# A two-layer decoder on one core: products with V in pieces, a new order of the group, and three changes at stage borders

**Profile.** How to read it: one execution, slowest core, us unless ns; L and a number is a source line. 1 busy time by engine, 2 the same in 40 slices (tenths; PEclk the granted TensorE clock), 3 DMA queues, 4 the chain that set the end, 5 groups by cost and what they waited for, 6 DMA issues and landing times. The chain is left out here.

```text
span 3035.9 us, 48875 instructions
## 1 busy us (share of the span) xinstructions
PE 2590.0 (85%) x14958; PEld 2098.7 (69%) x14958; DVE 1747.8 (58%) x3811; ACT 1242.9 (41%) x2877; POOL 387.8 (13%) x278
## 2 busy tenths in 40 slices
PE   6889888849999999999999999138888888888786
PEld 4666566549888888888888887125666666666664
DVE  1222233245666666666666664655776877867764
ACT  2333222225444444444444441124464554654542
POOL 0000000122101111111111110011211212112110
PEclk9999999879999999999999999569889889898896
DMA  5222222002222222222222223400000000000000
GB/s 148 66 65 65 65 65 59 29 25 56 75 76 78 79 79 76 78 78 79 79 76 78 78 78 81 115 3 10 8 16 16 5 18 16 4 16 7 18 8 7
DMA packets 170851, 157.92 MB, mean 52 GB/s; under 512 B 32866, under 2 KB 164460, under 8 KB 170764
## 3 DMA queue, kind: packets, MB, share of 16 engines
q1 hardware_dynamic: 166668, 153.29, 19.0%
q10 hardware_dynamic: 4096, 3.67, 0.4%
HBM read 82.44 MB, written 7.34 MB: 30 GB/s over the span
## 5 line engine op out<-in xcount | busy, mean ns | idle before, releaser
L899 PE MATMUL experts_bank<-experts_w,experts_slotsT 128*128 128x256 f32 x2048 | 479.0, 379 | 0.5 <-DMA experts_bias<-in_L_ffn_b 0.5
L899 PEld LDWEIGHTS experts_bank<-experts_w,experts_slotsT 128*128 128x128 f32 x2048 | 382.5, 190 | 52.0 <-DMA experts_bias<-in_L_ffn_b 0.9
L1043 DVE SCALAR_TENSOR_TENSOR mixed<-mixed,experts_rescale,experts_bank 112x257 f32<-112x257 f32 x512 | 234.2, 474 | 230.5 <-PE experts_bank L909 230.3
L868 PE MATMUL experts_bank<-experts_phi,x2T 128*112 128x128 f32 x2048 | 251.6, 278 | 46.1 <-DMA experts_phi<-in_L_ffn_phi 32.1
L909 PE MATMUL experts_bank<-experts_y,experts_combineT 128*112 128x257 f32 x1024 | 286.1, 385 | 4.5 <-DMA experts_y<-experts_y_mixed 3.7
L868 PEld LDWEIGHTS experts_bank<-experts_phi,x2T 128*112 128x112 f32 x2048 | 242.0, 181 | 54.6 <-issue 35.0
L879 PE MATMUL experts_bank<-experts_dispatch,X 112*128 112x128 f32 x2048 | 259.9, 278 | 3.9 <-POOL experts_dispatch L1058 3.9
L879 PEld LDWEIGHTS experts_bank<-experts_dispatch,X 112*128 112x128 f32 x2048 | 254.8, 194 | 11.5 <-POOL experts_dispatch L1058 4.2
L1058 POOL TENSOR_TENSOR experts_dispatch<-experts_dispatch,experts_factors 112x1024 f32<-112x1024 f32 x48 | 112.0, 2363 | 1030.5 <-DVE experts_factors L1017 1030.5
L1034 DVE TENSOR_TENSOR experts_y_mixed<-experts_bank,experts_bias 128x512 f32<-128x512 f32 x256 | 176.1, 688 | 112.7 <-PE experts_bank L899 99.6
L923 ACT ACTIVATE experts_slotsT<-experts_bank 128x512 f32<-128x512 f32 x256 | 152.8, 597 | 172.9 <-PE experts_bank L879 172.9
(11 more groups left out here) (310 smaller groups left out, 4415.9 us busy)
## 6 DMA issues: line engine op xcount, KB each, us to landing
experts_y<-experts_y_mixed SPq DMA_DIRECT2D x1024, 64.0 KB, 2.0
experts_w<-in_L_ffn_W SPq DMA_DIRECT2D x16, 1024.0 KB, 5.5
attn_key_scale<-in_x SPq DMA_DIRECT2D x32, 448.0 KB, 8.9
attn_ctx_rows<-in_ctx SPq DMA_DIRECT2D x8, 1500.0 KB
experts_bias<-in_L_ffn_b SPq DMA_DIRECT2D x16, 512.0 KB, 6.2
attn_bias<-in_fside_BxSxS SPq DMA_DIRECT2D x8, 656.2 KB, 19.1
short_ctx_rows<-in_ctx SPq DMA_DIRECT2D x32, 128.0 KB, 2.1
attn_x_in<-in_x SPq DMA_DIRECT2D x8, 448.0 KB, 10.8
```

The costliest lines, as they stand in the source:

```text
L868: last = nc.tensor.matmul(bank[0:S, i * SLOTS:(i + 1) * SLOTS], x2T[:, k, b * S:(b + 1) * S], phi[:, k, :], start=(k == 0), stop=(k == DC ...
L899: last = nc.tensor.matmul(bank[:, i * D:(i + 1) * D], slotsT[:, k, (2 * pair + i) % HELD, n, :], w[:, n, k, :], start=(k == 0), stop=(k == ...
L1043: nc.vector.scalar_tensor_tensor(sums, sums, rescale[:, j:j + 1], outs.banks[j % 2][0:S, 0:D + 1], ALU.mult, ALU.add).then_inc(outs.moved, 1)
```

**Starting point.**

| what | before |
|---|---|
| three timed runs | 3073.91, 3075.57, 3052.38 us |
| profiled execution | 3038.18 us, span 3035.9 us |
| granted TensorE clock over the span | 0.908 |
| busy: TensorE, VectorE, ScalarE, GpSimd | 2590.0, 1747.8, 1242.9, 387.8 us |
| decoder | 1955.15 to 3035.9 us |
| from one group's last `lin` to the next | 2324.12 to 2446.97 us |
| waits of TensorE in seven turns: `probsT`, `xqT`, `catT` on ScalarE | 37.4, 17.3, 17.3 us |

**Task.**

```python
x = _layernorm(x + _L0_attn_ref(x, k, v))                  # attention over 1024 shared keys
x = _layernorm(x + _L0_xattn_ref(x, ctx_1024, ctx_1024, fside_BxSxS2_0, ...))
x = _layernorm(x + _L0_ffn_ref(x, phi, W, b))              # 64 soft experts with 32 slots each
x = _layernorm(x + _L1_attn_ref(x, w, u, rk, rv, rr, ...)) # a recurrence over the tokens, and a channel mix
x = _layernorm(x + _L1_xattn_ref(x, ctx_1024, ctx_1024, mask_B_ik0, Wq, Wk, Wv, Wo))  # 16 heads of 16
x = _layernorm(x + _L1_ffn_ref(x, weight, bias, delta_w, delta_act))  # linear layer, 4-bit blocks of 32

def _L1_xattn_ref(queries, keys, values, valid_lens, Wq, Wk, Wv, Wo):
    ...
    scores = jnp.einsum('bhqe,bhke->bhqk', q, k) / math.sqrt(HD)
    scores = jnp.where(mask[:, None, None, :], jnp.float32(-1000000.0), scores)
    attn = jax.nn.softmax(scores, axis=-1)
    out = jnp.einsum('bhqk,bhke->bhqe', attn, v)
    return out.transpose(0, 2, 1, 3).reshape(...) @ Wo
```

**Modification.** The product with V of a batch is split by its four groups of four heads: three pieces `ah` are issued as steps of their own, each after its transposition, into the bank that the next fill will take, and `av` does the fourth piece and hands the bank over. SHORT_ORDER is a new sequence. The experts' engines no longer wait for the clearing of `mixed`, only VectorE's first addition into it does, and of `y` only the last column is set to one. The block ahead of the decoder works in quarters of 8 batches; ScalarE normalises the first three with a scale and a shift, VectorE the fourth. The decoder's first `x3` load is issued ahead of its weights.

```diff
+    def next_fill(self):
+        return self.banks[self.fills.k % len(self.banks)], self.fills.base + (self.fills.k + 1 + self.per)
...
-            pe.wait_ge(cleared, 3)
+            pe.wait_ge(cleared, 2)
...
                     if j == 0:
                         dve.wait_ge(rescale_ready, c + 1)
+                        if isinstance(c, int) and c == 0:
+                            dve.wait_ge(mixed_cleared, 1)
...
-            nc.gpsimd.memset(y[:, :, :, :], 1.0).then_inc(cleared, 1)
-            nc.gpsimd.memset(mixed[:, :, :], 0.0).then_inc(cleared, 1)
+            nc.gpsimd.memset(y[:, :, :, D], 1.0).then_inc(cleared, 1)
+            nc.gpsimd.memset(mixed[:, :, :], 0.0).then_inc(mixed_cleared, 1)
...
-            for h in range(2):
-                sp.wait_ge(norms[h].ready, HB)
-                sp.dma_start(x3[half(h)].rearrange("b s d -> s b d"), X2[:, half(h), :]).then_inc(stored, 16)
+            for h in range(4):
+                sp.wait_ge(norms[h].ready, QB)
+                sp.dma_start(x3[quarter(h)].rearrange("b s d -> s b d"), X2[:, quarter(h), :]).then_inc(stored, 16)
...
-            make_rstd(nc, act, norms[0], 0)
-            turning.move(act, 0, HC)
-            make_rstd(nc, act, norms[1], 0)
-            turning.move(act, HC, len(jobs))
+            turns = (0, 7, 13, 19)
+            for h in range(3):
+                make_rstd(nc, act, norms[h], 0)
+                act.wait_ge(shifted, h + 1)
+                for b in range(QB):
+                    x = X2[:, h * QB + b, :]
+                    nc.scalar.activation(x, x, ACT.Identity, scale=norms[h].rstd[:, b:b + 1], bias=shift[:, h, b:b + 1]
+                                         ).then_inc(norms[h].ready, 1)
+                turning.move(act, turns[h], turns[h + 1])
+            make_rstd(nc, act, norms[3], 0)
+            turning.move(act, turns[3], len(jobs))
...
+                if h < 3:
+                    dve.wait_ge(norms[h].rstd_ready, 1)
+                    nc.vector.scalar_tensor_tensor(shift[:, h, :], norms[h].moments[:, :, 0], -1.0, norms[h].rstd[:, :],
+                                                   ALU.mult, ALU.mult).then_inc(shifted, 1)
+                if h == 1:
...
-            for h in range(2):
-                normalise(nc, dve, norms[h], 0, X2[:, half(h), :], X2[:, half(h), :])
+            normalise(nc, dve, norms[3], 0, X2[:, quarter(3), :], X2[:, quarter(3), :])
...
-    "R.statA0 R.statA1 R.normA T.keep R.rstdA T.ctx2 T.k1 T.s0 R.xaT0 R.xaT1 T.s1 R.mix0 T.e0 R.mix1 T.k2 R.change0 "
...
+    "R.statA0 R.rstdA R.statA1 T.k1 T.v1 T.ctx2 R.normA T.s0 T.ctx3 R.xaT0 T.load3 T.e0 T.s1 R.xaT1 T.e1 T.keep T.pt0 "
+    "T.e2 R.change0 T.k2 T.e3 R.mix0 R.mix1 T.s2 R.mix2 T.ah0 T.pt1 R.scan_max0 R.kvr0 T.load2 R.scan_max1 T.pt2 T.s3 "
+    "T.e4 R.rec0 R.kvr1 R.kvr2 R.kvr3 R.kvr4 R.kvr5 T.pt3 T.e5 T.ah1 T.e6 T.ah2 R.rec1 T.av0 T.e7 R.rec2 T.k3 T.catT0 "
+    "T.s4 R.exp_decay R.soft_r R.scan_sum0 T.pt4 R.log_sum T.wo0 T.e8 R.scan_sum1 T.statD0 T.pt5 T.e9 T.s5 R.rec3 "
...
+                sp.dma_start(x3_in[:, :, :], x3[0:G].rearrange("b s d -> s b d")).then_inc(x3_loaded, 16)
                 for c in range(DC):
                     for n, tile in (("Wq", xq), ("Wk", xk), ("Wv", xv)):
...
+                def with_values(bank, b, quad):
+                    for i in range(4):
+                        head = head_at(quad, i)
+                        beyond = min(head + 3, head // HP * HP + HP)
+                        last = nc.tensor.matmul(bank[0:S, head * (HD + 1):beyond * (HD + 1)], probsT[:, b % 2, quad, i, :],
+                                                v_rows[:, b % 2, 0, head:beyond, :].rearrange("k h e -> k (h e)"), start=True, stop=True)
+                    return last
...
+                    elif name == "ah":
+                        b, quad = j // (QUADS - 1), j % (QUADS - 1)
+                        bank, empty = to_dve.next_fill()
+                        if quad == 0:
+                            later = max(f"v{b}", f"pt{QUADS * b}", key=lambda part: done(to_act, part, 0))
+                            pe.wait_ge(to_act.moved, done(to_act, later, g))
+                            pe.wait_ge(to_dve.moved, empty)
+                        else:
+                            pe.wait_ge(to_act.moved, done(to_act, f"pt{QUADS * b + quad}", g))
+                        with_values(bank, b, quad)
                     elif name == "av" and SHORT_KEYS:
-                        later = max(f"v{j}", f"pt{4 * j + 3}", key=lambda part: done(to_act, part, 0))
-                        pe.wait_ge(to_act.moved, done(to_act, later, g))
+                        pe.wait_ge(to_act.moved, done(to_act, f"pt{QUADS * j + QUADS - 1}", g))
                         bank, empty = to_dve.fill()
-                        pe.wait_ge(to_dve.moved, empty)
-                        for quad in range(QUADS):
...
-                        last.then_inc(to_dve.full, 1)
+                        with_values(bank, j, QUADS - 1).then_inc(to_dve.full, 1)
```

More of the change, by code:

```diff
@@ L790, in expert_block @@
     phi_loaded, w_loaded = sem("phi_loaded"), sem("w_loaded")
-    cleared = sem("cleared")
+    cleared, mixed_cleared = sem("cleared"), sem("mixed_cleared")
     shifted, dispatch_exp, tops_compared, tops_weighed, factors_ready, dispatch_ready = (sem(n) for n in (
@@ L959, in _ @@
             outs.open(dve)
-            dve.wait_ge(cleared, 3)
+            dve.wait_ge(cleared, 2)
             tt = nc.vector.tensor_tensor
@@ L1144, in change_block @@
     HP = P // HD
-    HB = B // 2
+    QB = B // 4
     LN2 = 0.6931471805599453
@@ L1148, in change_block @@
     inv = su.sbuf("inv", [S, B])
-    norms = [Norm(su, f"_{h}", HB) for h in range(2)]
+    norms = [Norm(su, f"_{h}", QB) for h in range(4)]
+    shift, shifted = su.sbuf("shift", [S, 3, QB]), su.sem("shifted")
     held, stored = su.sem("held"), su.sem("stored")
-    norm_step = Steps(su.sem("norm_step"), 8 + 2 * (HB + HB))
+    norm_step = Steps(su.sem("norm_step"), 8 + 2 * B)
     rows = {n: su.sbuf(f"{n}_rows", [P, DC, D]) for n in ("Wk", "Wv", "Wr", "Wcr")}
@@ L1181, in change_block, with quarter @@
     turning = Turning(nc, ctx, su, ident, jobs)
-    def half(h):
-        return slice(h * HB, h * HB + HB)
+    def quarter(h):
+        return slice(h * QB, h * QB + QB)
     with nc.Block() as block:
@@ L1192, in _ @@
                 sp.dma_start(destination, source).then_inc(loaded, 16)
-            for h in range(2):
-                sp.wait_ge(norms[h].ready, HB)
-                sp.dma_start(x3[half(h)].rearrange("b s d -> s b d"), X2[:, half(h), :]).then_inc(stored, 16)
-            sp.wait_ge(stored, 2 * 16)
+            for h in range(4):
+                sp.wait_ge(norms[h].ready, QB)
+                sp.dma_start(x3[quarter(h)].rearrange("b s d -> s b d"), X2[:, quarter(h), :]).then_inc(stored, 16)
+            sp.wait_ge(stored, 4 * 16)
         @block.tensor
@@ L1232, in _ @@
             norm_step.done(dve, nc.vector.reciprocal(inv[:, :], mixed[:, :, D]))
-            for h in range(2):
-                for b in range(h * HB, h * HB + HB):
+            for h in range(4):
+                for b in range(h * QB, h * QB + QB):
                     norm_step.raised(nc.vector.scalar_tensor_tensor(X2[:, b, :], mixed[:, b, 0:D], inv[:, b:b + 1], X2[:, b, :],
@@ L1237, in _ @@
                 norm_step.settle(dve)
-                take_moments(nc, dve, norms[h], norm_step, lambda engine: engine.sem_inc(held, 1), X2[:, half(h), :])
-                if h == 0:
+                take_moments(nc, dve, norms[h], norm_step, lambda engine: engine.sem_inc(held, 1), X2[:, quarter(h), :])
+                if h < 3:
[3 more added lines that the diff above has]
+                if h == 1:
                     dve.wait_ge(tweaks, 4)
@@ L1539, in where @@
                         return slice(first, first + size) if isinstance(g, int) else bass.ds(first, size)
-                    if name == "statA" and j == 0:
+                    if name == "statA" and j == 0 and isinstance(g, int) and g == 0:
+                        pass
+                    elif name == "statA" and j == 0:
                         sp.wait_ge(to_dve.moved, done(to_dve, "vc1", g - 1))
```

**Predicted.** The prediction took TensorE as the bound where it has work, and waits of other engines elsewhere. 8 + 8 + 9 + 33 = 58 us off 3074 gave about 3015, set to 3010 us, 8 times in 10 between 2955 and 3050.

**Outcome.** Faster: a run takes 0.74% less time than it did.

The changed kernel took 3040.15 us in the median of 20 runs (3033.04 to 3052.27); the kernel before took 3055.54 us in 20 runs beside it (3046.53 to 3077.94). The ratio of the two, from runs beside each other, is 0.9926, with a 95% interval of 0.9907 to 0.9945: about 23 us of 3055 faster. The two medians alone lie 15 us apart. The forecast sum was 58 us.

What follows compares the result with a forecast made beforehand.

Steps and rivals of the forecast that it cites:

- Experts' start: First product of the experts: starts once its first weights have landed, not after the clearing of `mixed`; about 8 us off.
- Block ahead of the decoder: Normalisations before the decoder: ScalarE takes 24 batches, VectorE the last 8, and the last store is halved; about 8 us off.
- the decoder's first load: Decoder's start: the load issued ahead of the weights moves up by 9.4 us, all on the chain of the first group.
- the smaller last store: End of the block ahead of the decoder: a store half as large saves about 4 of 10.4 us.
- VectorE's shorter work: Block ahead of the decoder: 8 batches left at the end save VectorE some 7.8 us, about 3 given back in waits.
- The three borders: Experts' start, block ahead of the decoder and decoder's first load: forecast at 8, 8 and 9 us off.
- The group: Decoder's turns: pieces of the product with V fill TensorE's waits; 4 us off each of seven turns, 5 at the tail.
- The strongest way to the other side: Early pieces and score products delay transpositions VectorE needs: 8 us more per turn, near 3105 us; slower by over 1%: 0.06.
- VectorE's chain stays: Decoder's turns: VectorE works 92.56 us of a 122.85 us turn, and the change leaves its chain in place; no size given.

**Why the direction was right and the size less than half.**

**Experts' start (forecast 8 us off): right.** The experts' first product no longer waits for the clearing of `mixed` but for its weights; the gap from the attention's last transposition to it went from 14.95 to 4.35 us, 10.6 off.

**Block ahead of the decoder (8 us off) and the decoder's first load, issued ahead of the weights (9.4 us off): right in the main.** The block went from 59.1 to 53.1 us: the smaller last store gave the 4 us forecast, VectorE's shorter work 2 where 5 were forecast. From the decoder's start to its first statistics it went from 13.95 to 4.35. The three borders gave 26 us by the trace, of 25 forecast.

**The group (4 us off each of seven turns, and 5 at the tail): this step failed, and it is the main cause of the small gain.** The changed kernel is about 23 us faster, what the borders gave, and its turns did not get shorter: they took 126.1 us in the mean, against 122.0 and 123.6 in two executions of the kernel before, and the tail behind the last turn stayed (154.6 and 154.0 us). The prediction took the pieces and the new order for one saving. They are two, with opposite signs. The pieces do save: with the product with V whole again in the new order, and nothing else changed, the kernel took 3077.2 us, against 3040.2 with them (3067.3 against 3045.6 with 19 idle clearings on VectorE ahead of the loop). The order costs: with V whole, the border changes kept and VectorE's loop put back in its old place by these clearings, the kernel took 3031.7 us in the old order and 3067.3 in the new one, 36 us more; without the clearings it was 3066.3 and 3077.2, 11 us more. With the loop in its old place, pieces and order together took 3045.6 us, not less than the 3031.7 of the three border changes alone (the intervals of the two ratios overlap, so that they cost something is not shown). The strongest way to the other side that the prediction named, pieces placed early that hold TensorE, is not what came: the pieces are the part that saves.

**Two steps of the sum do not add.** The sum took 25 us outside the group and 33 inside it as independent. With the three border changes alone, order and product of before, the kernel took 3066.3 us, ratio 0.9993: their 25 us did not come out at the end, and measured from there the new group is worth 26 us. What ties the two together is the place of the loop, told below. So that the group gave nothing holds against the border changes with the loop in its old place, and by the turns of the trace; it is not a worth of the group by itself.

**A piece of luck.** The 3040 us measured lie inside the range of 2955 to 3050 because the kernel before took 3055.5 us in 20 runs, and not the 3074 of the three runs from which the forecast was subtracted; with the ratio measured, 3074 would have become 3051.

**What the order does.** Read from the trace, and not shown by a run: in a stretch of 13 us of one turn of the changed kernel VectorE is busy for 12.36 and TensorE for 3.15, as the recurrence and the quantisation for the linear layer follow each other there on VectorE, and ScalarE's next step needs the recurrence. TensorE waits 9.45 us in one piece (seven waits of up to 9.6 in the seven turns) and works on at a granted clock of 0.50, that is 1.2 GHz, up to 2378 us; it is 1.00 from 2381 us on. Shown is that the obvious step isn't the limit: with the logarithm of the denominator moved behind two more steps of ScalarE the wait fell to 2.8 us, another of 5.9 us took its place, and the kernel took 3061.7 us. The remark in the prediction that VectorE's chain stays was the right reason for doubt, and the sum gave it no price.

**What the prediction didn't see: the place of the loop.** With the border changes alone the kernel should have been 25 us faster; it took 3066.3 us. Fewer normalisations on VectorE made its stream some 19 instructions shorter ahead of the decoder's loop, and at the new place it stops a second time at the head of a turn, for 9.4 us in six turns. With 19 clearings (0.30 us of work) in place of the missing instructions the same kernel took 3031.7 us, ratio 0.9883 (0.981 to 0.9956, four runs). And 237 clearings in the kernel before, which has no border change, brought the same stop up and made it 24 us slower (3087.4 against 3063.0), though they end inside a wait for a store that is there anyway. So a border change on VectorE lost 24 to 35 us in the loop behind it.

The stop itself is 9.4 us of those 35. Part of the rest shows in the granted clock. The 16 us from a turn's first statistics on (length, busy TensorE, weight loads, VectorE, ScalarE, GpSimd; granted clock; DMA share and GB/s) are the first window with the borders alone (order and product of before, no clearings), the second in the kernel before:

```profile
2581.72:2597.72 16.00, 12.36 (x86) 9.98 (x86) 11.10 (x30) 7.89 (x22) 1.68 (x1) 0.79 0.00 1
```

```profile
2576.28:2592.28 16.00, 13.43 (x97) 9.26 (x97) 14.39 (x34) 10.76 (x30) 1.68 (x1) 1.00 0.00 1
```

In the same time VectorE does 11.10 us of work with the second stop and 14.39 without. The eight transpositions at the loop's head (the timeline of TensorE, of the borders alone and of the kernel before) wait 3.35 us for VectorE with the borders alone and 1.90 in the kernel before, and then take 1.58 us and 0.98:

```profile
2587.39 1.58 PE L1589 MATMUL short_bank<-ident,short_xn 112*128 112x112 f32 x8 [3.35 <-DVE short_xn L1108]
```

```profile
2580.49 0.98 PE L1569 MATMUL short_bank<-ident,short_xn 112*128 112x112 f32 x8 [1.90 <-DVE short_xn L1102]
```

Behind the longer wait this work ran at a lower clock; the 16 score products just ahead of the wait took 1.13 us in both. In the six turns these 16 us had a granted clock of 0.69 to 0.79 with the borders alone and 0.68 to 0.79 in the kernel before with 237 clearings, each with the second stop. Without it they had 1.00 six times in this profile of the kernel before, but 0.79 to 1.00 in another, and 0.61 to 1.00 in the borders alone with the 19 clearings. So in the old order a clock below 0.8 came with every second stop, and it comes without one too. The Trainium skill ("TensorE: Matmul & The Clock Gate", What's actually happening) has two levels of 1.2 and 2.4 GHz with the throttled one as the default; the trace agrees, with 0.50 and 1.00 as the granted clock of whole stretches. Between the two profiled executions of the borders alone, without and with the 19 clearings, the spans differ by 28.9 us: 15.5 in the seven turns, 7.2 in the tail behind them, and 6.2 ahead of the first turn, where the clearings can't be the reason, as the experts already started 7.2 us apart. How the time beyond the stop divides between the clock and the rhythm of the turns wasn't measured.

**Still open.** Putting the loop back is shown to help the borders alone, by 35 us. In the new order it is not shown to: with V whole the kernel took 3067.3 us with the clearings and 3077.2 without, with the logarithm later 3047.7 and 3061.7, with the whole change 3045.6 and 3040.2. The intervals of the ratios overlap in all three, though the second stop (10.4 us in six turns of the whole change) went each time. With V whole and in the whole change the turns did not get shorter either (908.4 against 906.1 us, 882.7 against 882.9). Something else holds the turn of the new order; what it is, is read from one stretch of the trace, and not proved. And the new group with the borders of before, which would give its worth by itself, was not run.

**What to carry to other kernels.**

Price a new order apart from the splitting that it carries, and run each alone: here the pieces saved 22 to 37 us and the order took back 11 to 36, and a TensorE that is busy 2.6 us less in a turn left the turn no shorter. After any edit ahead of a hot loop, compare the waits at the loop's head that nothing in the profile ends ("issue"), on every engine that the edit shortened or lengthened; a stage that is 26 us faster can lose it all in a loop that wasn't touched. If such a stop appears, some idle instructions ahead of the loop, in a wait that is there anyway, are a cheap trial, and the gain of an edit should be judged with the loop in more than one place.

**What the runs showed of the hardware that was not expected.**

VectorE stops for 2.6 to 2.9 us in the mean at the first instruction of six of the turns in all these kernels, and in some for another 1.5 to 1.9 us at its next one; the profile names no releaser. The instruction queue had 58, 60, 59, 58, 60 and 59 packets in the six profiled executions without the second stop, and 65, 67, 65, 66 and 66 in the five with it: about seven more, for six more stops. The Trainium skill ("Runtime: NRT & Kernel Launch", Instruction fetch mechanics) says that a jump to an instruction outside the fetched window forces a fetch before work goes on; the stop at the head of these turns and the packets agree.

VectorE also stops where nothing jumps. Among 237 clearings in a row, which wait for nothing, it stood still for 0.32 us after 104 and for 2.36 us after 128 more.

The same section of the Trainium skill puts a fetched block at 256 instructions and calls the crossing of a block's border mostly hidden. The place that is 19 instructions earlier and the one that is 237 later lie 256 apart and show the same stop, which agrees with the first, and would with 128, the distance of the two stops among the clearings. If these stops are such crossings, 2.36 us among clearings and 9.4 us over six turns are far from hidden, and there the measurement decides. That these stops are the border of a block is an inference from the distances and the packets; no row shows an instruction's address.

The same kernel also runs its loop in different rhythms: from the second turn on 122.8 to 122.9 us each in one profile of the kernel before, 122.85 to 126.44 in another.
